# Two-block transformer on one core: taking the attention heads' transposes, row maxima and exponentials one step apart instead of in pairs

## The chip, the core and the metric

The program runs on one NeuronCore of a Trainium2 chip. Its engines each work through their own instruction list in order and wait for one another through semaphores: TensorE (PE, with its weight loads shown as PEld), VectorE (DVE), ScalarE (ACT), GpSimd (POOL) and SyncE (SP), which here only issues DMAs. The metric is the device time of one execution in microseconds (us). The kernel before was timed three times: 2710.66, 2724.81 and 2713.64 us, median 2713.64. The profiled execution is the one of 2710.66 us.

## The reference

Eight images of 512 tokens by 128 channels pass through two blocks. All values are float32.

```python
# block 0, each of 8 images
h = layernorm(x) * (1 + ca) + sa
x = x + ga * L0_attn(h)          # 16-head linear attention (elu+1), proj, MLP 128-512-128 with gelu
h = layernorm(x) * (1 + cb) + sb
x = x + gb * L0_ffn(h)           # 8 experts, all used: silu(x@Wg) * (x@Wu) @ Wd, summed
# block 1
h = layernorm(x) * (1 + ca) + sa
x = x + ga * L1_attn(h)          # 8-head causal softmax attention, rank-one bias on the scores
h = layernorm(x) * (1 + cb) + sb
x = x + gb * L1_ffn(h)           # 16 heads of 64, below
# L1_ffn
scores = (x@Wq * 64**-0.5) @ (x@Wk).T            # per head, 512 x 512
probs  = softmax(scores)
v      = sum over the 2 best of 8 experts (gate x@Ws) of sigmoid(gate) * (x@Wv[e])
attn   = probs @ v
out    = sum over heads and the 2 best of 8 output experts (gate x@Wd) of attn @ Wo[e]
```

The change lies in the last of these, the 16-head attention: per image four query tiles of 128 tokens by 16 heads, so 64 "heads" m = 0 to 63, each a 128x512 score tile.

## The kernel before, in words

Each engine runs one Python-written list of stages. `schedule` interleaves two lists: behind each mark of the main stage it writes as many marks of the stages beside it as keep the two in proportion. A mark is where a stage's generator yields. For image b the long stages are

- "experts": the eight experts, 32 marks, beside which run attention 0 and the LayerNorms of the image after, the values of L1_ffn (POOL products, DVE reductions) and the finish of the image before;
- "heads" of image b-1, one step k per mark, beside which run attention 1 of image b ("attn1"), its gates and its key and value projections ("early").

The last image's heads have nothing beside them. So the program holds eight heads stages: six alike (images 0 to 5, beside attn1 and the rest of the next image), one that also has values beside it (image 6), and one alone (image 7).

`HEAD_STEPS` is the list of steps of a heads stage: 64 head steps and, ahead of some even ones, extra steps (queries, back, mixed, result) that use one PSUM bank between them and the turned probabilities. Every image has one order for each engine. For an even head x (the odd step behind it does less):

- PE, L1123: the scores of x and x+1 into banks S0 and S1 (images 0 to 6; four banks in the last image), each on 64 of the 128 rows of the array. Scores of x wait until the exponential of x-2 has read its bank (x-4 in the last image).
- PE, L1154: probabilities times values for the pair three and four steps back (16 matmul records); it waits for `pT_r`, the copies of its turned probabilities.
- PE, L827 with pr: `turned_at` gives a pair of heads to transpose. `pair_at(k, 2)` makes it heads k-3 and k-2 of an odd step k, that is, the pair before the pair of the last scores, one step after them.
- DVE, L1679: the row maximum (negated) of x and x+1, both in the even step.
- ACT, L1329: the exponential of x and x+1, both in the even step, each with a row sum.
- ACT, L1342: every second pair, the copy oaT of a finished group of four heads.
- ACT, L1345: the copies prT of the two transposed tiles, both in the odd step. prT has three buffers.

Attention 1 beside it works in pairs too, with two banks F0 and F2 and no second set: scores (L985, with the causal mask L987), maxima (DVE L1561), exponentials (ACT L1256), transposes (PE L827 with arena), copies (ACT L1250), and only then the next scores. It is one chain through four engines; what fills its waits is whatever each engine's list has between two of its marks.

## Time and profile before

| what | value |
|---|---|
| profiled execution, device time | 2710.66 us |
| its span | 2708.9 us |
| mean granted TensorE clock | 0.941 |
| PE matmul busy | 2336.6 us, 86% |
| DVE busy | 1477.4 us, 55% |
| ACT busy | 1361.3 us, 50% |
| POOL busy | 808.3 us, 30% |
| DMA | 101.15 MB, mean 37 GB/s |

The shares are averages over stages with different limits. Matmul records overlap, since a matmul is issued while the one before it drains: the time that a group of matmuls costs PE is read from its start to the start of the next group, not from its length. A float32 matmul shows as two records. In a timeline row "x8" is eight records run one behind the other, and the bracket at the end is the engine's idle time ahead of the row and who ended it.

### The profile page before, as it was taken

To read this page: it belongs to the slowest core of one execution; us is meant where nothing else is said; L and a number is where in the kernel's file an instruction comes from. 1 tells how busy PE (TensorE), PEld (TensorE's weight loads), DVE (VectorE), ACT (ScalarE), POOL (GpSimd) and SP (SyncE) were. 2 spreads that over 40 slices of the span, in tenths; PEclk is the share of its full clock that TensorE was granted. 3 is DMA by queue.
4 is the path that set the end of the run, shared out by engine and by line. 5 is a ranking of instruction groups with operands and counts; after the bars stand their busy time and mean duration, and the time that the engine had idled before them with its cause. 6 is when DMAs were issued, how large, how long until landed. Compare 5 with 4: busy or idle time off the path is not lost. (4 is left out here: it accounts for less than half of the span.)

```text
span 2708.9 us, 41424 instructions
## 1 busy us (share of the span) xinstructions
PE 2336.6 (86%) x15724; PEld 1371.4 (51%) x15724; DVE 1477.4 (55%) x2621; ACT 1361.3 (50%) x2944; POOL 808.3 (30%) x373
## 2 busy tenths in 40 slices
PE   3797698998979898898989989898989988898697
PEld 2343344665446544565446644465445653465465
DVE  4332576446744577446754568445763457547743
ACT  0334343764456534764447634666347641574374
POOL 1000284004810167003730058001660038104700
PEclk7895798999999999999989999999999999998698
DMA  2010020003101130002200121011300022001111
GB/s 84 30 50 29 4 63 12 17 24 90 48 1 32 48 75 24 17 17 79 56 13 17 52 62 48 1 33 47 76 23 17 17 72 67 1 17 36 25 32 36
DMA packets 210689, 101.15 MB, mean 37 GB/s; under 512 B 137367, under 2 KB 189620, under 8 KB 210492
## 3 DMA queue, kind: packets, MB, share of 16 engines
q1 hardware_dynamic: 205052, 95.74, 13.0%
q10 hardware_dynamic: 5440, 2.75, 0.4%
q8 instruction: 127, 2.08, 0.3%
q14 instruction: 70, 0.57, 0.1%
HBM read 77.48 MB, written 20.99 MB: 36 GB/s over the span
## 5 line engine op out<-in xcount | busy, mean ns | idle before, releaser
L812 POOL TENSOR_TENSOR prod<-pv,mixv 128x1024 f32<-128x1024 f32 x218 | 644.8, 2994 | 137.2 <-DVE vals L1642 118.1
L1329 ACT ACTIVATE pr<-bank,nmax 128x512 f32<-128x512 f32 x512 | 347.1, 683 | 369.8 <-DVE nmax L1679 369.5
L1679 DVE TENSOR_REDUCE nmax<-bank 128x1 f32<-128x512 f32 x512 | 329.0, 684 | 340.6 <-PE bank L1123 337.5
L752 POOL TENSOR_TENSOR rstd<-vareps,minus_half 128x4 f32<-128x4 f32 x48 | 54.9, 1143 | 1391.3 <-DVE vareps L1433 1391.3
L1227 ACT ACTIVATE arena<-bank 128x512 f32<-128x512 f32 x256 | 152.9, 597 | 418.4 <-PE bank L945 393.8
L1642 DVE TENSOR_REDUCE vals<-prod 128x128 f32<-128x1024 f32 x224 | 269.2, 1209 | 68.1 <-POOL prod L812 67.9
L945 PE MATMUL bank<-h1T,Wg 128*128 128x512 f32 x512 | 270.2, 610 | 33.0 <-ACT arena L1227 15.5
L1154 PEld LDWEIGHTS bank<-prT,vals 128*64 128x64 f32 x3584 | 200.4, 141 | 185.2 <-issue 169.7
L827 PE MATMUL bank<-ident,pr 128*128 128x128 f32 x2048 | 285.5, 283 | 7.7 <-ACT prT L1345 5.4
L1530 DVE TENSOR_TENSOR arena<-bank,arena 128x512 f32<-128x512 f32 x256 | 175.3, 685 | 210.6 <-PE bank L948 105.0
L1345 ACT ACTIVATE prT<-bank 128x512 f32<-128x512 f32 x512 | 279.5, 605 | 20.2 <-PE bank L827 19.9
L953 PE MATMUL bank<-arena,Wd 128*128 128x512 f32 x512 | 264.8, 601 | 19.9 <-DVE arena L1530 19.9
L948 PE MATMUL bank<-h1T,Wu 128*128 128x512 f32 x512 | 269.0, 607 | 11.4 <-DVE arena L1530 11.4
L1561 DVE TENSOR_REDUCE nmax<-bank 128x1 f32<-128x128 f32 (+3 forms) x256 | 113.8, 486 | 291.0 <-PE bank L987 290.9
L1154 PE MATMUL bank<-prT,vals 128*64 128x128 f32 x3584 | 255.4, 286 | 6.2 <-ACT prT L1345 5.6
L827 PEld LDWEIGHTS bank<-ident,pr 128*128 128x128 f32 x2048 | 229.1, 144 | 60.7 <-issue 57.4
L1256 ACT ACTIVATE arena<-bank,nmax 128x128 f32<-128x128 f32 (+3 forms) x256 | 121.8, 526 | 133.7 <-DVE nmax L1561 133.4
L953 PEld LDWEIGHTS bank<-arena,Wd 128*128 128x128 f32 x512 | 97.5, 192 | 146.7 <-issue 118.9
L948 PEld LDWEIGHTS bank<-h1T,Wu 128*128 128x128 f32 x512 | 98.7, 194 | 140.0 <-issue 114.7
L1123 PE MATMUL bank<-keys_even,qs 64*128 64x512 f32 x512 | 158.8, 681 | 6.8 <-ACT pr L1329 6.8
L985 PE MATMUL bank<-arena,attT 32*128 32x512 f32 (+3 forms) x512 | 111.6, 514 | 52.3 <-ACT arena L1250 51.1
L1123 PE MATMUL bank<-keys_odd,qs 64*128 64x512 f32 x512 | 154.5, 673 | 0.0
(239 smaller groups left out, 2943.4 us busy)
## 6 DMA issues: line engine op xcount, KB each, us to landing
Wg<-in_L_ffn_Wg SPq DMA_DIRECT2D x64, 256.0 KB, 2.7
Wu<-in_L_ffn_Wu SPq DMA_DIRECT2D x64, 256.0 KB, 3.1
Wd<-in_L_ffn_Wd SPq DMA_DIRECT2D x64, 256.0 KB, 3.7
out_rows<-on SPq DMA_DIRECT2D x32, 512.0 KB, 2.6
onR<-out_rows SPq DMA_DIRECT2D x32, 512.0 KB, 4.1
xin<-in_L_attn_x SPq DMA_DIRECT2D x8, 256.0 KB, 5.4
mask_rows<-masko SPq DMA_DIRECT2D x8, 256.0 KB, 4.3
maskR<-mask_rows SPq DMA_DIRECT2D x8, 256.0 KB, 7.2
```

Source lines behind the costliest of these rows:

```text
L812: g.tensor_tensor(*value_piece(n), ALU.mult).then_inc(vprod_r[0], 1)
L827: last = pe.transpose(dst[:, i * P:(i + 1) * P], src(i), ident[:, :])
L945: pe.matmul(F0[:, :], Wg[:, e % 2, j * P:(j + 1) * P], hbT[:, :], start=True, stop=True).then_inc(gu_g[0], 1)
L948: pe.matmul((F2, F3)[n % 2][:, :], Wu[:, e % 2, j * P:(j + 1) * P], hbT[:, :], start=True, stop=True).then_inc(gu_u[0], 1)
L953: pe.matmul(F1[:, :], Wd[:, e % 2, j, :], act[:, m % 3, :], start=(m == 0), stop=(m == n_all - 1)).then_inc(down_ps[0], 1)
L1123: pe.matmul(S[(x + odd) % len(S)][:, :], qs[half, j % 3, r, :], keys[half, p, :], start=True, stop=True).then_inc(s_ps[0], 1)
L1154: last = pe.matmul(OB[DS * odd:DS * odd + DS, at:at + P], vals[:, j, h - 1 + odd, :], prT[:, (m - 1 + odd) % 3, j * P:(j + 1) * P], start= ...
L1329: s.activation(pr[:, m % NPR, :], S[m % len(S)][:, :], ACT.Exp, bias=nmax[:, m % NPR:m % NPR + 1], accum_out=den[:, i % 2, h:h + 1]).then_ ...
L1345: s.activation(prT[:, m % 3, :], probs_bank(b, m)[:, :], ACT.Copy).then_inc(pT_r[0], 1)
L1530: v.tensor_tensor(act[:, n % 3, :], (F2, F3)[n % 2][:, :], silu[:, n % 2, :], ALU.mult).then_inc(act_r[0], 1)
L1642: v.tensor_reduce(vals[:, i, HQ * q:HQ * q + HQ, :], prod[:, m % NPROD, :].rearrange("p (h d e) -> p h d e", h=HQ, e=NE), X_AXIS, ALU.add) ...
L1679: v.tensor_reduce(nmax[:, n % NPR:n % NPR + 1], S[n % len(S)][:, :], X_AXIS, ALU.max, negate=True).then_inc(nmax_r[0], 1)
```

## The change

`turned_at` gives heads k-2 and k-1 in an even step k, where it gave k-3 and k-2 in an odd one. These are the same two heads, one step earlier. On ACT the copies prT no longer follow `turned_at`: each step copies its own one, head k-2. The exponential and the row maximum are likewise taken one per step: head x in step x, where the even step had both. What is computed, the number of instructions and the banks and buffers stay the same.

```diff
-def pair_at(k, lag):
-
-    m = HEAD_OF[k] - lag
-    return (m - 1, m) if m % 2 and 0 <= m < N2 else ()
-
-
 def turned_at(k):
 
-    return pair_at(k, 2)
+    m = HEAD_OF[k] - 2
+    return (m, m + 1) if m % 2 == 0 and 0 <= m < N2 else ()
...
# ACT, in steps()
-                    for m in (x, x + 1) if kind == "head" and x % 2 == 0 else ():
-                        wait(s, nmax_r, b, m + 1)
-                        if m >= NPR:
-                            wait(s, p_T, b, m - NPR + 1)
+                    if kind == "head":
+                        wait(s, nmax_r, b, x + 1)
+                        if x >= NPR:
+                            wait(s, p_T, b, x - NPR + 1)
...
-                    for m in turned_at(k):
+                    m = lagging(k, 2)
+                    if m is not None:
                         wait(s, p_T, b, m + 1)
                         s.activation(prT[:, m % 3, :], probs_bank(b, m)[:, :], ACT.Copy).then_inc(pT_r[0], 1)
...
# DVE, in steps()
-                    for n in (m, m + 1) if kind == "head" and m % 2 == 0 else ():
-                        wait(v, s_ps, b, n + 1)
-                        if n >= NPR:
-                            wait(v, pr_r, b, n - NPR + 1)
+                    if kind == "head":
+                        wait(v, s_ps, b, m + 1)
+                        if m >= NPR:
+                            wait(v, pr_r, b, m - NPR + 1)
```

Line numbers of the changed kernel are 4 or 5 lower than before. On TensorE, in a step of image 6's heads stage with attention 1 beside it, the list of before reads so (from one pair of scores, L1123, to the next; "ident,pr" are the heads' transposes, "ident,arena" those of attention 1, L985 and L987 its scores):

```order
L1123 MATMUL bank<-keys_even,qs 128x512 x2
L1154 MATMUL bank<-prT,vals 64x128 x8
L985 MATMUL bank<-arena,attT 128x384 x2
L987 MATMUL bank<-causal_bf,ident_bf 128x128 x2
L1007 MATMUL bank<-ident,o1T 128x128 x2
L827 MATMUL bank<-ident,pr 128x128 x8
L827 MATMUL bank<-ident,arena 128x128 x6
```

The same stretch of TensorE's list in the changed kernel:

```order
L1118 MATMUL bank<-keys_even,qs 128x512 x2
L1149 MATMUL bank<-prT,vals 64x128 x8
L822 MATMUL bank<-ident,pr 128x128 x8
L980 MATMUL bank<-arena,attT 128x384 x2
L982 MATMUL bank<-causal_bf,ident_bf 128x128 x2
L1002 MATMUL bank<-ident,o1T 128x128 x2
L822 MATMUL bank<-ident,arena 128x128 x6
```

The eight transposes of the heads stood between attention 1's scores and its transposes; now they stand ahead of its scores. ScalarE's list at the same place, before (pr,den are the heads' exponentials, "arena<-bank,nmax" those of attention 1, "arena<-bank" its copies):

```order
L1329 ACTIVATE pr,den<-bank,nmax 128x512 x2
L1256 ACTIVATE arena<-bank,nmax 128x384 x2
L1345 ACTIVATE prT<-bank 128x512 x2
L1250 ACTIVATE arena<-bank 128x384 x2
L1329 ACTIVATE pr,den<-bank,nmax 128x512 x2
```

and of the change:

```order
L1324 ACTIVATE pr,den<-bank,nmax 128x512
L1341 ACTIVATE prT<-bank 128x512
L1251 ACTIVATE arena<-bank,nmax 128x384 x2
L1324 ACTIVATE pr,den<-bank,nmax 128x512
L1341 ACTIVATE prT<-bank 128x512
L1245 ACTIVATE arena<-bank 128x384 x2
L1324 ACTIVATE pr,den<-bank,nmax 128x512
```

The second exponential of the pair has moved behind attention 1's exponentials, and a copy prT stands between the two. In the last image, where nothing stands beside, ScalarE's list of before reads for two pairs:

```order
L1329 ACTIVATE pr,den<-bank,nmax 128x512 x2
L1345 ACTIVATE prT<-bank 128x512 x2
L1329 ACTIVATE pr,den<-bank,nmax 128x512 x2
L1342 ACTIVATE oaT<-bank 128x256
L1345 ACTIVATE prT<-bank 128x512 x2
L1321 ACTIVATE qs<-bank 128x512
```

and of the change:

```order
L1324 ACTIVATE pr,den<-bank,nmax 128x512
L1341 ACTIVATE prT<-bank 128x512
L1324 ACTIVATE pr,den<-bank,nmax 128x512
L1341 ACTIVATE prT<-bank 128x512
L1324 ACTIVATE pr,den<-bank,nmax 128x512
L1341 ACTIVATE prT<-bank 128x512
L1324 ACTIVATE pr,den<-bank,nmax 128x512
L1337 ACTIVATE oaT<-bank 128x256
L1341 ACTIVATE prT<-bank 128x512
L1316 ACTIVATE qs<-bank 128x512
```

Two exponentials and then two copies have become exponential, copy, exponential, copy. TensorE's and VectorE's lists in the last image hold the same instructions in the same order in both kernels.

## Rows read from the trace of the kernel before

**Rows 1.** Busy time by stretch (us, count), granted clock (PEclk), DMA share, GB/s

```profile
1694.90:1883.80 188.90, 167.59 (x1538) 108.86 (x1538) 88.15 (x176) 122.51 (x298) 9.35 (x7) 0.98 0.10 29
2320.60:2475.80 155.20, 138.04 (x1249) 89.00 (x1245) 72.36 (x141) 101.46 (x243) 12.93 (x9) 0.99 0.06 17
2475.80:2564.40 88.60, 58.40 (x438) 41.92 (x438) 75.62 (x68) 26.09 (x63) 72.91 (x22) 0.70 0.13 29
2564.40:2681.90 117.50, 111.77 (x1122) 77.77 (x1122) 49.03 (x81) 82.94 (x207) 1.27 (x1) 0.99 0.11 30
```

**Rows 2.** Longest of PE's waits from 1694.9 to 1883.8 (us, times, longest)

```profile
PE bank L985 <- ACT arena L1250: 6.7, 10, 1.2
```

**Rows 3.** Timeline of the last image (start, length, engine, line), PE, DVE and ACT

```profile
2618.98 1.13 PE L1123 MATMUL bank<-keys_odd,qs 64*128 64x512 f32 x4
...
2620.04 1.09 PE L1154 MATMUL bank<-prT,arena 128*64 128x128 f32 x16
2620.14 1.29 DVE L1679 TENSOR_REDUCE nmax<-bank 128x1 f32<-128x512 f32 x2 [0.29 <-PE bank L1123]
2620.87 0.69 ACT L1329 ACTIVATE pr<-bank,nmax 128x512 f32<-128x512 f32 x1 [1.12 <-DVE nmax L1679]
...
2621.07 1.09 PE L827 MATMUL bank<-ident,pr 128*128 128x128 f32 x8
...
2622.09 1.13 PE L1123 MATMUL bank<-keys_odd,qs 64*128 64x512 f32 x4
...
2622.21 0.38 ACT L1342 ACTIVATE oaT<-bank 128x256 f32<-128x256 f32 x1
2622.47 1.09 ACT L1345 ACTIVATE prT<-bank 128x512 f32<-128x512 f32 x2
...
2623.70 1.09 PE L1154 MATMUL bank<-prT,arena 128*64 128x128 f32 x16 [0.49 <-ACT prT L1345]
```

**Rows 4.** Timeline of image 6's heads: attention 1's scores, heads' transposes, its transposes

```profile
2371.62 1.13 PE L1123 MATMUL bank<-keys_even,qs 64*128 64x512 f32 x4
...
2373.70 0.92 PE L985 MATMUL bank<-arena,attT 32*128 32x384 f32 x4
...
2374.81 1.02 DVE L1561 TENSOR_REDUCE nmax<-bank 128x1 f32<-128x384 f32 x2 [0.75 <-PE bank L987]
2374.89 1.04 PE L827 MATMUL bank<-ident,pr 128*128 128x128 f32 x8
2375.41 1.05 ACT L1256 ACTIVATE arena<-bank,nmax 128x384 f32<-128x384 f32 x2 [0.46 <-DVE nmax L1561]
...
2376.04 1.02 PE L827 MATMUL bank<-ident,arena 128*128 128x128 f32 x6
...
2376.99 1.13 PE L1123 MATMUL bank<-keys_even,qs 64*128 64x512 f32 x4
```

**Rows 5.** Timeline of image 5's heads: attention 1's transposes, its copies, its next scores

```profile
2067.65 0.88 PE L827 MATMUL bank<-ident,arena 128*128 128x128 f32 x6
2068.36 1.04 PE L827 MATMUL bank<-ident,pr 128*128 128x128 f32 x8
...
2068.80 0.86 ACT L1250 ACTIVATE arena<-bank 128x384 f32<-128x384 f32 x2
...
2069.72 0.91 PE L985 MATMUL bank<-arena,attT 32*128 32x384 f32 x4 [0.32 <-ACT arena L1250]
```

**Rows 6.** VectorE's timeline where a heads stage begins (image 4)

```profile
1702.14 1.29 DVE L1679 TENSOR_REDUCE nmax<-bank 128x1 f32<-128x512 f32 x2 [1.31 <-PE bank L1123]
1703.35 0.86 DVE L1425 BATCH_NORM_STATS2 stats<-h_odd 128x6 f32<-128x128 f32 x4
...
1705.96 1.24 DVE L1440 TENSOR_SCALAR nrm_o<-h_odd,mv,rstd 128x128 f32<-128x128 f32 x4 [1.13 <-POOL rstd L752]
...
1711.95 1.41 DVE L1548 TENSOR_SCALAR arena<-bank,parity 128x512 f32<-128x512 f32 x2 [1.66 <-PE bank L969]
```

**Rows 7.** VectorE's timeline beside the key projections of image 5

```profile
1848.73 1.21 DVE L1600 TENSOR_REDUCE pick<-arena 128x128 f32<-128x1024 f32 x1
```

## The prediction on record

> **What bounds the kernel now.** I read the page's busy shares first: PE 86%, DVE 55%, ACT 50%. Then I cut the span into its stages with the view of busy time by stretch. In a heads stage beside attention 1 (189 us from its first scores to its last, six alike) PE is busy for 168 us at a granted clock of 0.98 [rows 1]: 21 us are idle in all. The last image's heads are tighter still, 112 of 118 us. Only the stretch from 2475.8 to 2564.4, where DVE is busy for 76 of 89 us with the values beside it, is not PE's. So in eight heads stages the order of PE's list nearly sets the time. There is little idle time to win, and each new wait of PE adds its whole length. The waits by releaser then say on whom PE waits in such a stage: most of all attention 1's scores on the ACT copy that frees their bank, ten times, 6.7 us [rows 2].
>
> Last I read timelines. Without anything beside it, a pair of heads costs PE 1.06 us for the scores (2618.98 to 2620.04), 1.03 for probabilities times values, 1.02 for the transposes: 3.11 a pair [rows 3]. DVE's maxima begin 1.16 behind the scores, ACT's exponentials 0.73 later, the two of them take 1.34, oaT 0.26, the two copies prT 1.09; then PE goes on, 0.14 after the copies' end. With the oaT copy that chain is too long for 3.11, and PE waits 0.49: value matmuls stand 3.66 apart there (2620.04 to 2623.70), and 3.11 to 3.6 in other pairs. I take 3.35 as the mean.
>
> **The change part by part.** It adds and removes no instruction; every term is a wait. All sums are made against the profiled execution, 2710.66 us with a span of 2708.9; it is 3.0 below the median of the three runs.
>
> (A) *Attention 1's scores, then heads' transposes, then its transposes.* Before, the heads' transposes stood between attention 1's scores and its transposes and so filled the time in which DVE takes the maxima and ACT the exponentials [rows 4]: scores at 2373.70, maxima 1.11 later, exponentials 0.60 after those, its transposes 0.63 after that, next heads' scores 0.95 after them. Now the heads' transposes come first. Counting from the heads' scores: value matmuls 1.06, transposes 2.09, attention 1's scores 3.11, maxima 4.22, exponentials 4.82, its transposes 5.45, next scores 6.40, against 5.37 measured (2371.62 to 2376.99). That is 1.03 more. The second exponential adds a little: its maximum now stands behind attention 1's maxima (4.22 + 1.02 + 0.65 = 5.9) and it behind attention 1's exponentials, so it ends at about 6.6, and the second score tile, which needs its bank, waits 0.2. I take 1.2 (bounds 0.6, where another extra step fills the gap, and 1.6, where ACT has more in line). The order lists of both kernels show three such steps in each of the six alike stages and seven in image 6's: 25 x 1.2 = 30 us (15 to 40).
>
> (B) *Attention 1's transposes, then heads' transposes, then its scores.* Here the heads' transposes covered the copies [rows 5]: its transposes at 2067.65, copies 2068.80 to 2069.66, scores at 2069.72 after a wait of 0.32. Now the heads' transposes are first, and its own start 1.02 later, at 2068.67. Six records are 0.7 of PE; the first three end at 2069.0, the copies follow at about 2069.15 and take 0.86, so its scores come at 2070.1: 0.35 later. I take 0.3 (0 to 0.45); four such steps in six stages and two in image 6: 26 x 0.3 = 8 us (0 to 12).
>
> (C) *Start of a heads stage.* The LayerNorm ahead of attention 1 holds PE there. DVE had two maxima (1.29) ahead of its statistics [rows 6], now one; the second falls into the gap of 1.13 in which DVE waits for POOL's rstd anyway. The same happens one step earlier with the result of the experts. That is 0.6 twice, a gain of 1.2 a stage, in seven: -8 us (-10 to 0).
>
> (D) *The next step.* Attention 1's projections now stand behind the heads' transposes, 1.02 later, and the second maximum behind L1548's two operations (1.41), which wait for them [rows 6]. Before, that maximum began 0.65 + 1.66 ahead of L1548; so it is late by 0.65 + 1.66 + 1.02 + 1.41 = 4.7. Its exponential had some 2.5 to spare (it ended 3.3 after the scores, by the lengths of rows 3; the next scores came 3.1 + 2.6 after them, 2.6 being the three groups of projections at about 0.87). The next second score tile, and the value matmuls behind it, are late by 2.2. Six stages (image 6 has another order): 13 us (4 to 20).
>
> (E) *Steps where PE's list keeps its order.* ACT's second copy prT now follows exponential, copy, exponential. The first copy has to wait for the first transposes, and the pair's copies end about 0.35 later (worked out under G). Where attention 1's exponentials or copies stand behind them and PE waits for those, it costs that; three steps in six stages: 18 x 0.33 = 6 us (0 to 12).
>
> (F) *The rest of a heads stage, beside gates and projections.* Three things: pairs with nothing long beside them fall under the loop of G; the second maximum gets behind a gate operation in some four steps (1.21 [rows 7]), or behind attention 1's last divisions, which delays the exponential and the value matmuls one step on by up to 1; and two key or value projections that stood ahead of the heads' transposes (0.86 each by the halves of a 1.7 group) now stand behind, so that ACT's copies of them come between the pair's copies. Step by step I get 0.7, 1.0, 0.5, 1.0 and 0.5, together 3.7 a stage, 22 us in six (5 to 35), and 1 in image 6's. The DVE-bound stretch there [rows 1] I put at nothing: DVE has the same work, and a maximum that comes later finds its scores ready. If that cover fails it is one maximum, 0.65, in each of some twelve steps, 8 us, inside the range.
>
> (G) *The last image.* Only ACT's order changes. A loop closes that was not there: value matmuls (1.03), the first head's half of the transposes (0.51), 0.1 until ACT sees it, copy (0.6), exponential (0.67 and 0.1 for the row sum), with every second pair oaT (0.26), copy (0.6), 0.14, next value matmuls: 3.75 or 4.01, mean 3.88, against 3.35 [rows 3]. Eleven pairs have no extra step: 11 x 0.53 = 6; seven have the short one (0.43): about 0.2 each, 1.5; where a long extra step fills PE nothing. 8 us (0 to 14).
>
> Sum: 30 + 8 - 8 + 13 + 6 + 22 + 1 + 8 = 80 us, 2710.7 + 80 = 2791 us. With all low ends the terms give 14 (2725), with all high ends 134 (2845).
>
> **The rivals.**
>
> *Faster.* The finer alternation could free the chain instead of lengthening it: copy and exponential of one head follow each other at once, the heads' transposes no longer wait behind attention 1's, and PE finds the prT copies done. For it: the start of a stage does get shorter (C), and 6.7 us a stage are waits of attention 1's scores on ACT [rows 2], which an earlier copy could take away. Against it: in every step read, attention 1's copies come later, not earlier, and its maxima are not what gets ahead. Price: -1.2 x 7 and half of those waits, 3.4 x 7: 2711 - 32 = 2679 us. It decides if the waits of L985 shrink by 1 us a stage or more. The Trainium skill ("Perfetto Trace Analysis", Optimization Strategy) advises interleaving regimes whose most-contended engines differ; by that rule spreading exponentials among other work would speak for this case. Rows 4 show the reverse for PE's own list, where the change takes an interleaving away.
>
> *No change.* Each step's lateness could be taken up by the next step's waits: PE is idle for 21 us a stage, and if A to F only move them, about 2713 us remain. Against it: those waits stand at other places (LayerNorm, the prologue), and a late step has nothing behind it that could be skipped.
>
> *Much slower.* New pauses of 1 us in every third step could let TensorE's clock fall. The stretch in which PE was busy for 58 of 89 us had a granted clock of 0.70, those with 89% and 95% busy had 0.99 [rows 1]. In the changed stages PE would be busy for 168 of some 200 us, 84%. If the clock came to 0.93, the 168 us would grow by 5%, 8 a stage, 59 in seven: 2850 us. The Trainium skill ("TensorE: Matmul & The Clock Gate", HAM oscillation) describes just such bursts with pauses, in which the array falls back to half clock. The pauses of 1.2 us that the trace already has stand at a clock of 0.98 to 0.99, which speaks against it here.
>
> That the change does nothing can be left out: the lists differ as shown.
>
> **How the numbers follow.** Forecast (2791) 0.74; much slower 0.10; no change 0.08; faster 0.08. Within 0.5% (14 us), which is about what a measurement of this kernel can tell from no change, lies the third case: 0.08; faster 0.08; slower 0.84. The range goes from the sum of the low ends, 2725, to the much slower case, 2850. It leaves out the faster case, most of no change and the far side of the much slower one.
>
> **What would show it right or wrong.** In the trace after, PE's waits in a heads stage should grow from 21 to about 32 us, with the largest new rows for attention 1's transposes on its exponentials (A) and its scores on its copies (B); a stage should last 10 to 12 us longer. The last image's heads, 117.5 us before, should take 125, its pairs without extras 3.75 to 4.0. The experts stages and the DVE-bound stretch should not move. The forecast is wrong if the waits of L985 shrink, if PE's busy time in a stage grows at a lower clock, or if the lateness of steps A and D shows but the stage keeps its length.

## The result, and the profile after

| | before | changed |
|---|---|---|
| median of the runs beside each other | 2712.15 us (2708.44 to 2724.81) | 2794.92 us (2791.95 to 2800.89) |
| profiled execution | 2710.66 us | 2791.24 us |
| its span, mean granted clock | 2708.9 us, 0.941 | 2789.5 us, 0.931 |

The ratio is 1.03, with a 95% interval of 1.0261 to 1.0339: slower by 80.6 us in the profiled executions. 2791 was forecast. The sum came out; several of its terms did not, and this part is mostly about those.

From the page of the changed kernel, the busy times of the engines:

```profile
PE 2402.2 (86%) x15724; PEld 1394.2 (50%) x15724; DVE 1492.0 (53%) x2621; ACT 1392.8 (50%) x2944; POOL 794.4 (28%) x373
```

PE has the same instructions and is busy for 65.6 us more. Part of that is the clock: the mean granted clock fell from 0.941 to 0.931, which is about 385 us at the lower of two levels instead of 320, and since half the work is done in them, 33 us lost. Part is the score tiles: in 61 pairs instead of 20 the second tile began more than 0.6 us behind the first and not beside it, and PE was busy with scores for 363 us instead of 313. By stretch, in the changed kernel (columns as in [rows 1], first three stretches):

```profile
1730.40:1930.60 200.20, 178.86 (x1537) 113.79 (x1536) 89.03 (x176) 126.12 (x298) 10.34 (x8) 0.94 0.09 27
2371.30:2548.40 177.10, 154.83 (x1257) 97.13 (x1254) 74.48 (x144) 105.45 (x247) 13.17 (x9) 0.93 0.05 14
2548.40:2643.30 94.90, 60.75 (x438) 41.00 (x438) 87.20 (x69) 26.73 (x64) 63.79 (x22) 0.71 0.11 27
```

Against [rows 1] a stage of images 0 to 5 grew from 188.9 to 200.2 us, while its idle time stayed at 21.3 (200.2 less 178.9) and its clock fell from 0.98 to 0.94. Image 6's stage can't be read from the second rows alone, since that of [rows 1] begins 4.7 us into it: from its first scores (2315.9 before, 2371.0 after) it grew by 17.3 us ahead of the DVE-bound stretch, 159.9 to 177.1, and by 6.3 in it, where DVE's busy time rose from 75.6 to 87.2 with one instruction more. The last image grew by 2.9 (table below).

I then cut each heads stage into its pairs, from the start of one pair's scores to the next pair's, and took the difference to before. Pairs 0 to 30 of images 0 to 5, image 6 and the last image, in us, for all kernels of this study:

| kernel | images 0 to 5 | image 6 | last image |
|---|---|---|---|
| before | 191.0 191.6 190.2 194.1 189.0 192.4 | 211.8 | 117.5 |
| changed | 198.0 200.3 201.0 195.8 200.2 198.4 | 235.7 | 120.4 |
| e1, PE's order alone | 203.5 203.1 202.1 201.9 202.0 201.9 | 221.6 | 117.9 |
| e2, exponentials and maxima alone | 198.6 196.8 197.4 195.9 196.9 199.4 | 227.0 | 118.8 |
| e3, all but the maxima | 197.3 198.6 197.7 202.3 198.0 197.9 | 223.6 | 120.5 |
| e5, changed, with filling | 195.8 196.3 197.7 196.7 196.1 195.9 | 236.3 | 120.7 |
| e6, before, with filling | 191.4 193.9 190.4 194.3 191.8 190.5 | 217.1 | 117.7 |
| e7, change in pairs 29 and 30 | 188.1 188.2 187.1 188.5 187.1 188.5 | 212.3 | 118.2 |
| e8, change in chosen pairs | 187.1 186.2 187.5 186.2 187.5 186.2 | 210.8 | 120.7 |
| e9, exponentials alone | 191.3 194.3 190.4 194.3 191.7 194.4 | 214.8 | 118.2 |
| e10, maxima together in image 6 | 198.0 200.3 202.8 197.4 197.9 197.6 | 229.2 | 120.1 |
| e11, reduction ahead of product | 200.0 195.8 200.2 195.7 199.0 198.4 | 230.8 | 120.7 |

The stretch ahead of the first heads stage, which no edit touches, differs between these profiled executions by up to 11 us. The last pairs and experts stages vary too, by -2.1 to +8.2 us in all against before in four kernels that keep their order there (e4, e6, e7, e8). That scatter is in every total; stages are the finer measure, though not free of it: pair 2 of images 0 to 5 took either 5.8 us or 7.1 to 7.6, also in kernels that leave it as it was, and the last image took 120.7 us in e8, whose edit does not reach it.

**Where the 80.6 us are.** Images 0 to 5 +45.4 (pairs 0 to 30), the last pairs and the experts +9.0, image 6 +23.9, from the last image's first scores to the end +2.0, the start +0.3: 80.6. The +9.0 lie about as high as the scatter just named reaches, so no run shows them to be the change's. By pair, in images 0 to 5: pairs 4, 6 and 11 (steps of kind A) +20.7; 5, 7, 8 and 9 (kind B) +23.1; 0 and 1 (C) -7.3; 2 and 3 (D) +12.7, which is -5.0 and +17.7; 13 and 14 (E) +2.7; 17 to 28 (F) +18.6; and 29 and 30, which no step of the prediction had, -25.9. The -5.0 of pair 2 are scatter: e7, whose edit begins at pair 29, shows -4.6 there.

### The profile page after: what moved, and what is told of

Read it like the earlier page. It is cut to its first block, busy times and chain, and to the rows that moved or that the text cites. A ratio compares the mean times of both kernels' runs of the same rounds, so it can differ in the third digit from the quotient of the medians.

```text
span 2789.5 us, 41424 instructions
## 1 busy us (share of the span) xinstructions
PE 2402.2 (86%) x15724; PEld 1394.2 (50%) x15724; DVE 1492.0 (53%) x2621; ACT 1392.8 (50%) x2944; POOL 794.4 (28%) x373
## 4 chain that ended last, share of the span: by engine, by line
PE 57%; DVE 9%; issue 8%; ACT 8%; POOL 4%; DMA 1%; ACTq 0%; DVEq 0%; SPq 0%; POOLq 0%
PE bank L822 9%; PE bank L1118 9%; PE bank L1149 8%; PE bank L940 5%; PE bank L943 5%; PE bank L948 4%; POOL prod L807 3%; PE bank L980 3%; ACT pr L1324 2%; PE bank L1130 2%; DVE nmax L1675 2%; ACT prT L1341 2%; PE bank L1040 2%; ACT arena L1245 1%; PE bank L1107 1%
## 5 line engine op out<-in xcount | busy, mean ns | idle before, releaser
L807 POOL TENSOR_TENSOR prod<-pv,mixv 128x1024 f32<-128x1024 f32 x218 | 636.3, 2953 | 155.9 <-DVE vals L1638 119.8
L1675 DVE TENSOR_REDUCE nmax<-bank 128x1 f32<-128x512 f32 x512 | 339.8, 685 | 360.1 <-PE bank L1118 357.0
L1341 ACT ACTIVATE prT<-bank 128x512 f32<-128x512 f32 x512 | 306.4, 599 | 111.0 <-PE bank L822 94.8
L822 PE MATMUL bank<-ident,pr 128*128 128x128 f32 x2048 | 293.1, 287 | 10.5 <-ACT prT L1341 5.5
L1149 PEld LDWEIGHTS bank<-prT,vals 128*64 128x64 f32 x3584 | 206.5, 145 | 189.7 <-issue 155.5
L1526 DVE TENSOR_TENSOR arena<-bank,arena 128x512 f32<-128x512 f32 x256 | 175.3, 686 | 212.3 <-ACT arena L1222 109.2
L1149 PE MATMUL bank<-prT,vals 128*64 128x128 f32 x3584 | 263.2, 293 | 4.6 <-ACT prT L1341 4.6
L822 PEld LDWEIGHTS bank<-ident,pr 128*128 128x128 f32 x2048 | 229.2, 145 | 69.0 <-issue 61.4
L1118 PE MATMUL bank<-keys_even,qs 64*128 64x512 f32 x512 | 191.6, 710 | 18.3 <-ACT pr L1324 18.3
L1118 PE MATMUL bank<-keys_odd,qs 64*128 64x512 f32 x512 | 171.2, 672 | 5.1 <-ACT pr L1324 5.1
```

The lines of the kernel that those rows point to most:

```text
L807: g.tensor_tensor(*value_piece(n), ALU.mult).then_inc(vprod_r[0], 1)
L822: last = pe.transpose(dst[:, i * P:(i + 1) * P], src(i), ident[:, :])
L1118: pe.matmul(S[(x + odd) % len(S)][:, :], qs[half, j % 3, r, :], keys[half, p, :], start=True, stop=True).then_inc(s_ps[0], 1)
L1149: last = pe.matmul(OB[DS * odd:DS * odd + DS, at:at + P], vals[:, j, h - 1 + odd, :], prT[:, (m - 1 + odd) % 3, j * P:(j + 1) * P], start= ...
L1341: s.activation(prT[:, m % 3, :], probs_bank(b, m)[:, :], ACT.Copy).then_inc(pT_r[0], 1)
L1675: v.tensor_reduce(nmax[:, m % NPR:m % NPR + 1], S[m % len(S)][:, :], X_AXIS, ALU.max, negate=True).then_inc(nmax_r[0], 1)
```

## The experiments

### The parts of the change

**e1** keeps exponentials and maxima paired and moves only PE's transposes (and ACT's two copies with them) to the even step:

```diff
-    m = HEAD_OF[k] - lag
-    return (m - 1, m) if m % 2 and 0 <= m < N2 else ()
+    m = HEAD_OF[k] - 2
+    return (m, m + 1) if m % 2 == 0 and 0 <= m < N2 else ()
```

> TensorE's part alone: the heads' transposes one step earlier, ScalarE's two prT copies with them in the even step, exponentials and row maxima in pairs as before. Theory P (TensorE's order is what costs: attention 1's chain of scores, maxima, exponentials and transposes loses its cover): the steps with attention 1's scores ahead of its transposes cost about 1.0 us each and those the other way round up to 1.4 us, because both copies now stand ahead of attention 1's copies on ScalarE: 2750 to 2780 us. Theory S (splitting maxima and exponentials is what costs, TensorE's order is harmless): 2705 to 2720 us. Last image: as before, 117.5 us, by both.

Measured: 2785.05 us, ratio 1.0235 (1.0195 to 1.0275), just above the range of Theory P and far from Theory S. **e2** does the opposite: one exponential and one maximum a step, PE and the copies as before:

```diff
-                    for m in (x, x + 1) if kind == "head" and x % 2 == 0 else ():
+                    for m in (x,) if kind == "head" else ():      # ACT
...
-                    for n in (m, m + 1) if kind == "head" and m % 2 == 0 else ():
+                    for n in (m,) if kind == "head" else ():      # DVE
```

> Maxima and exponentials one per step, TensorE's order and the two prT copies in the odd step as before. Theory P: attention 1 keeps its cover; what is late is the second exponential where attention 1's or a gate operation stands ahead of it: +10 to +30 us, 2722 to 2742. Theory S: most of the 80 us, 2770 to 2795. In the last image the order of the lists is E, E, oaT, p, p as before, so its heads keep 117.5 us by both.

Measured: 2771.99 us, ratio 1.0183 (1.0143 to 1.0224): the range of Theory S, not of P. **e3** is the whole change with DVE's two maxima left in the even step.

> The changed kernel with the two row maxima back in the even step. Theory P: what depends on the second maximum goes: at the fourth pair of a heads stage (value matmuls 3.1 us behind the scores in the changed kernel instead of 1.1) about 2 us a stage, and at the two pairs beside the gates about 1.5; the 1.2 us gained at the stage's start and the 2.5 to 3.8 us gained at the pair with the late result are lost again if they come from VectorE: 2785 to 2800 us. Theory S: 2740 or less, since the split maxima are the cause.

Measured: 2776.07 us, ratio 1.0216 (1.0159 to 1.0273), between the ranges of both theories. **e4** is the change in the last image alone (each of the four places asks `is_last(b)`).

> The whole change in the last image only. The prediction's step G says +8 us (2720). The trace of the changed kernel read pair by pair says +2 to +3 us (2714 to 2716), since the loop through ScalarE lengthens only every second pair without an extra step, by 0.2.

Measured: 2721.17 us, ratio 1.0 (0.9975 to 1.0024); the last image took 120.4 us against 117.5, as expected. It stands pair by pair in the trace, 0.2 or 0.4 us in the same ten pairs as in the changed kernel, and is too small to show in the time of the whole program.

**e9** is one exponential a step alone.

> Only ScalarE's exponentials one per step; row maxima in pairs, TensorE's order and the prT copies as before. It parts the loss of maxima and exponentials (both split, TensorE as before: ratio 1.018) in two. If the maxima behind VectorE's values and gate operations are what costs, most of it goes here: image 6 from +15 us to +3 or less, the pair beside the gates (+1.4) to 0, 2725 to 2740 us. If it is ScalarE's own queue, the second exponential behind attention 1's exponentials and copies, the loss stays: 2755 to 2770 us.

Measured: 2728.37 us, ratio 1.0054 (1.0037 to 1.007). Of the 1.8% of e2 the exponentials alone give 0.5; image 6 grew by 3.0 in place of 15.2 and pair 28 by 0 in place of 1.4, as the first of the two readings said.

What the five say: neither theory holds by itself. Each of the two parts costs most of the whole alone, and they don't add. In images 0 to 5 PE's order alone (e1) cost 66 us, more than the whole change with its 45. In e1 pairs 4 and 6 grew by 0.5 to 1.6, pairs 5, 7 and 9 by 1.9 to 2.6. The second of these is not the wait alone: in image 4 of e1 the granted clock was 0.77 in pair 5, 0.80 in pair 7 and 0.84 in pair 9, where before had 1.00 in pairs 5 and 7; and pair 9 grew by only 0.3 in the changed kernel. How late a step of A or B is thus depends on ACT's order too. Pair 11, a step of A, grew by 0.4 in e1, by 0.7 in e9, by 0.8 in e2 and by 1.3 in the changed kernel, so the exponentials are the larger part there.

The split maxima cost little in images 0 to 5 where the rest of the change is in place (43.5 in e3, 45.4 with them) and 29 where it is not (8.1 in e9, 36.7 in e2). In image 6 they cost 12 us both times (23.9 against 11.8, 15.2 against 3.0).

Pair 3, the step of D, grew by 2.3 to 3.8 in the changed kernel, by 0 in e1, by 0.2 in e9, by 0.9 in e2 and by 1.6 to 1.8 in e3. So D is for the most part the second exponential together with PE's order, each of which costs next to nothing there alone; the second maximum adds 0.7. The changed kernel there, timeline of PE, DVE and ACT:

```profile
1747.87 1.12 PE L1118 MATMUL bank<-keys_even,qs 64*128 64x512 f32 x2
1747.97 0.60 ACT L1233 ACTIVATE v<-bank 128x512 f32<-128x512 f32 x1 [1.15 <-PE bank L966]
1749.13 0.69 ACT L1324 ACTIVATE pr<-bank,nmax 128x512 f32<-128x512 f32 x1 [0.56 <-DVE nmax L1675]
1749.96 1.12 PE L1118 MATMUL bank<-keys_even,qs 64*128 64x512 f32 x2 [0.97 <-ACT pr L1324]
1751.01 1.09 PE L1149 MATMUL bank<-prT,vals 128*64 128x128 f32 x16
```

The second exponential (1749.13) stands behind attention 1's projections copied by ACT, and the second score tile waits for it. There is a price beside the wait: two score tiles on the two halves of the array start 1.06 apart from what follows when they run together [rows 3], and here each takes its own 1.05 (1749.96 to 1751.01).

### The clock

**e5** is the changed kernel with five more transposes of PE into an unused part of a bank, ahead of attention 1's waits where that bank is free; **e6** puts the same into the kernel before. They change no result.

```diff
+            def keep_busy(count):
+                for _ in range(count if out_bank["free"] else 0):
+                    pe.transpose(OB[:, 2 * P:3 * P], ident[:, :], ident[:, :])
...
+                        if n < 2 * H1 and sum(b) >= 1:
+                            keep_busy(5)
                         wait(pe, p1T_r, b, n)
...
+                    if n < 2 * H1 and n % 2 and sum(b) >= 1:
+                        keep_busy(5)
                     for m in (n - 1, n) if n < N1 and n % 2 else ():
                         wait(pe, p1_r, b, m + 1)
```

> The changed kernel with five extra 128x128 transposes of the identity (about 0.64 us, into columns that nothing reads) ahead of each wait of attention 1's first 16 heads in which the bank is free: the fifth and seventh pair of a heads stage and some in image 6. Theory C (the clock): the sixth pair's +1.7 to +2.4 us and the eighth pair's +2.2 (in three of six stages) are TensorE at 1.2 GHz after the pauses of the pair ahead; with the pauses filled both fall to +0.3 and the time at the lower clock inside the heads stages falls from about 170 us to about 110; the fillers cost up to 1 us a stage where there is no pause: 2770 to 2788 us against 2795. Theory W (those pairs wait for another engine): they keep their lengths and the fillers are added: 2795 to 2805.

> Control: the same fillers in the kernel before. By both theories there is next to no time at the lower clock to win back beside attention 1, so the fillers cost what does not fit into its pauses, 0.5 to 3 us a stage: 2715 to 2735 us.

Measured: e5 2785.52 us, ratio 1.0254 (1.0227 to 1.028); e6 2727.65 us, ratio 1.0032 (1.0017 to 1.0046). The clock is read best by pair. Pairs 3 to 7 of image 4 before, in turn (columns as in [rows 1]):

```profile
1713.60:1720.60 7.00, 5.92 (x53) 4.06 (x52) 1.78 (x5) 5.15 (x14) 0.00 (x0) 1.00 0.01 2
1720.60:1728.30 7.70, 5.53 (x55) 3.42 (x54) 2.61 (x8) 4.36 (x16) 0.00 (x0) 1.00 0.00 1
1728.30:1732.80 4.50, 4.18 (x40) 2.60 (x36) 1.43 (x3) 3.26 (x11) 0.00 (x0) 1.00 0.00 0
1732.80:1741.90 9.10, 7.26 (x66) 4.46 (x64) 3.80 (x9) 5.83 (x16) 0.00 (x0) 1.00 0.01 2
1741.90:1747.30 5.40, 5.08 (x57) 3.28 (x56) 2.64 (x7) 4.21 (x12) 0.00 (x0) 1.00 0.00 0
```

the same five of the changed kernel:

```profile
1748.10:1757.40 9.30, 7.03 (x52) 4.34 (x53) 3.03 (x8) 6.08 (x16) 0.00 (x0) 1.00 0.01 2
1757.40:1766.30 8.90, 6.30 (x54) 3.73 (x54) 2.52 (x8) 5.14 (x16) 0.00 (x0) 0.86 0.00 1
1766.30:1773.10 6.80, 6.38 (x38) 3.87 (x40) 1.51 (x3) 3.06 (x10) 0.00 (x0) 0.69 0.00 0
1773.10:1783.60 10.50, 8.05 (x64) 4.80 (x64) 4.10 (x10) 6.30 (x17) 0.00 (x0) 0.87 0.01 2
1783.60:1791.20 7.60, 7.07 (x56) 4.35 (x56) 2.28 (x6) 4.40 (x13) 0.00 (x0) 0.73 0.00 0
```

and four of them in e5, pairs 4 to 7:

```profile
1756.60:1765.50 8.90, 7.83 (x75) 5.57 (x73) 2.57 (x8) 4.76 (x15) 0.00 (x0) 1.00 0.01 3
1765.50:1770.20 4.70, 4.27 (x42) 2.67 (x38) 1.47 (x3) 3.33 (x11) 0.00 (x0) 1.00 0.00 0
1770.20:1780.30 10.10, 9.34 (x83) 6.56 (x82) 3.71 (x9) 6.28 (x17) 0.00 (x0) 1.00 0.01 2
1780.30:1785.90 5.60, 5.07 (x56) 3.23 (x54) 2.63 (x7) 4.32 (x12) 0.00 (x0) 1.00 0.00 0
```

A granted clock of 0.69 is a mix of the two levels, 2.4 GHz for a part of the time and 1.2 GHz for the rest. Before, PE worked through all five at 1.00. In the changed kernel it was idle for 2.3 us of pair 3 and 2.6 of pair 4 (1.1 and 2.2 before); the lower level came at the end of pair 4 and took most of pair 5, which lasted 6.8 us instead of 4.5 though its idle time was 0.4. After the pauses of pair 6 it came again, in pair 7. With the idle places filled, in e5, all stayed at 1.00 and pair 4 kept its 8.9 us: pair 5 took 0.1 us more than before in five of six stages (1.7 to 2.4 without the filling), pair 7 0.2 in all (2.2 in three). Time at the lower level in the seven stages with attention 1: 103 us before, 171 in the changed kernel, 107 in e5, and 211 in e1, where the clock is a larger part of the loss than in the changed kernel. The six alike stages were 30.2 us over before with the filling, 45.4 without: 15 us of the change are the clock. The totals alone would not show it, as the intervals of e5 (1.0227 to 1.028) and of the changed kernel (1.0261 to 1.0339) overlap, and image 6 gained nothing by the filling (236.3 against 235.7). The Trainium skill ("TensorE: Matmul & The Clock Gate", HAM oscillation) describes the clock swinging between its two levels in a kernel whose bursts of matmuls are parted by waits for a DMA; by that rule the added pauses should cost matmul time beyond their own length, and here they did, 15 us against 30. The filling paid in the changed kernel only: it added some time of its own, pair 8 grew by 0.8, and in the kernel before it was a loss of 0.3%.

### Where the change gained

In pair 29 the result's matmuls wait for the bank of a turned head. Before, timeline of PE, DVE and ACT, the scores being at 1871.65:

```profile
1871.74 3.15 DVE L1440 TENSOR_SCALAR nrm_o<-h_even,mv,rstd 128x128 f32<-128x128 f32 x4 [0.90 <-POOL rstd L752]
1874.81 1.27 DVE L1679 TENSOR_REDUCE nmax<-bank 128x1 f32<-128x512 f32 x2
...
1876.86 0.38 ACT L1342 ACTIVATE oaT<-bank 128x256 f32<-128x256 f32 x1
1877.12 1.09 ACT L1345 ACTIVATE prT<-bank 128x512 f32<-128x512 f32 x2
1877.78 1.16 PE L1141 MATMUL bank<-WoG,ymT 128*128 128x128 f32 x8 [2.95 <-ACT prT L1345]
```

and in the changed kernel, the scores at 1921.07:

```profile
1919.64 3.15 DVE L1436 TENSOR_SCALAR nrm_o<-h_even,mv,rstd 128x128 f32<-128x128 f32 x4
1922.71 1.27 DVE L1675 TENSOR_REDUCE nmax<-bank 128x1 f32<-128x512 f32 x2
...
1923.43 0.69 ACT L1324 ACTIVATE pr<-bank,nmax 128x512 f32<-128x512 f32 x1 [1.64 <-DVE nmax L1675]
1924.10 0.59 ACT L1341 ACTIVATE prT<-bank 128x512 f32<-128x512 f32 x1
1924.74 1.16 PE L1136 MATMUL bank<-WoG,ymT 128*128 128x128 f32 x8 [0.50 <-ACT prT L1341]
```

With two exponentials and oaT ahead of the first copy, PE waited 2.95; with exponential, copy in turn it waits 0.50. But ACT's order is the smaller part of this. The maxima also began 1.64 us behind the scores in place of 3.16, since LayerNorm's `nrm_o` on DVE, ahead of them in the list, began 1.43 ahead of the scores in place of 0.09 behind them. The same wait of PE in the other kernels, alike in all six stages:

| kernel | wait (us) |
|---|---|
| before | 2.95 |
| e9, exponentials alone | 2.95 |
| e1, PE's order and the paired copies | 2.7 |
| e7, the change in pairs 29 and 30 | 2.0 |
| e3, all but the maxima | 1.86 |
| e2, exponentials and maxima | 0.97 |
| changed | 0.50 |

The change's order in these two pairs gives 0.9 (e7). The other 1.5 come only with the change in the pairs ahead, and most of that with the maxima: they are 1.36 between e3 and the changed kernel and 1.98 between e9 and e2. This is the rival "faster", true at one place in 32. **e7** uses the change's order in pairs 29 and 30 of images 0 to 5 alone; **e8** in pairs 0, 1, 18, 20, 22, 29, 30 of those and 0, 19, 21, 22 of image 6, the pairs that had got shorter. Each of the four places of the change asks:

```diff
+def one_each(b, k):
+    return HEAD_OF[k] >= 0 and HEAD_OF[k] // 2 in ((0, 1, 18, 20, 22, 29, 30) if sum(b) < NB - 2 else (0, 19, 21, 22) if sum(b) == NB - 2 else ())
```

> The kernel before, with the changed order (TensorE, ScalarE and VectorE) only in the last two full pairs (30 and 31 of 32) of the heads stages of images 0 to 5. Theory R: the result step there needs the bank of the first transposed head alone, and its copy came behind two exponentials, oaT; one exponential and then the copy frees the bank 2.5 to 3.8 us earlier: -3 and -1 us a stage, -20 to -25 us in six, about 2690 us. Rival: the gain in the changed kernel came from stages that had slipped against VectorE's and POOL's work, then nothing here: 2705 to 2718.

> The changed order only in the pairs that got shorter in the changed kernel: pairs 1, 2, 19, 21, 23, 30 and 31 of images 0 to 5, pairs 1, 20, 22 and 23 of image 6, the last image as before. If a pair's length depends on its own order, the gains add: -1.1 -1.0 -4.5 a stage and -2.5 in image 6, about -40 us, 2672. If the gains were repayments of the waits of the pair ahead (pairs 19, 21 and 23 follow lengthened ones), only those of pairs 30 and 31 and the first two remain: 2680 to 2690.

Measured: e7 2709.52 us, ratio 0.9974 (0.9946 to 1.0002), which is not clear of no change and lies in the range of the rival. Its trace has pairs 29 and 30 shorter by 16.9 us in the six stages, where the changed kernel had 25.9: some 9 us of that gain need the pairs ahead. e8 2692.07 us, ratio 0.9893 (0.9865 to 0.9922), close above the second range of its expectation and 20 us short of the first. It beats both kernels: 1.1% under the kernel before and, by the two ratios, about 4% under the changed one. In its stages pairs 0 and 1 keep their -7.4 us, 18, 20 and 22 keep -6.8, as in the changed kernel; these gains belong to the order in those pairs. Pairs 29 and 30 keep 12.1 of 25.9, so half of that gain was tied to what stood ahead. Another 4.7 us of the stages' 27.6 are pair 2, which the edit leaves alone.

### VectorE's products in image 6

That stage grew by 23.9 us where 9 had been forecast, 6.7 of it in pairs 24 to 30, which DVE bounds. e3 had no loss there (-1.1) and e9 neither (0.0), e2 had 5.4, so it hangs on the maxima. Those pairs before, by stretch and by DVE's instructions (line, count, busy us and mean ns, idle before):

```profile
2475.80:2527.70 51.90, 38.21 (x278) 25.64 (x278) 49.40 (x44) 20.62 (x51) 45.34 (x15) 0.77 0.07 21
```

```profile
L1642 DVE TENSOR_REDUCE arena<-prod 128x128 f32<-128x1024 f32 x19 | 22.6, 1206 | 1.6 <-POOL prod L812 1.6
L1634 DVE TENSOR_TENSOR prod<-pv,mixv 128x1024 f32<-128x1024 f32 x7 | 18.1, 2590 | 0.0
L1679 DVE TENSOR_REDUCE nmax<-bank 128x1 f32<-128x512 f32 x14 | 9.0, 681 | 1.3 <-PE bank L1123 1.2
```

and in the changed kernel, in the same two views:

```profile
2548.20:2606.70 58.50, 41.35 (x276) 25.75 (x277) 55.96 (x45) 20.42 (x50) 40.31 (x15) 0.74 0.07 19
```

```profile
L1630 DVE TENSOR_TENSOR prod<-pv,mixv 128x1024 f32<-128x1024 f32 x7 | 26.8, 3824 | 0.0
L1638 DVE TENSOR_REDUCE arena<-prod 128x128 f32<-128x1024 f32 x19 | 22.8, 1208 | 2.2 <-POOL prod L807 2.2
L1675 DVE TENSOR_REDUCE nmax<-bank 128x1 f32<-128x512 f32 x15 | 10.2, 681 | 1.4 <-PE bank L1118 1.3
```

Each maximum and reduction takes what it took; the seven products take 3.82 us instead of 2.59, 8.7 together. DVE and POOL of the changed kernel on one time axis show why:

```profile
2579.21 0.68 DVE L1675 TENSOR_REDUCE nmax<-bank 128x1 f32<-128x512 f32 x1
2579.80 4.13 DVE L1630 TENSOR_TENSOR prod<-pv,mixv 128x1024 f32<-128x1024 f32 x1
...
2579.43 2.79 POOL L807 TENSOR_TENSOR prod<-pv,mixv 128x1024 f32<-128x1024 f32 x1 [2.35 <-DVE arena L1638]
2585.20 5.68 POOL L807 TENSOR_TENSOR prod<-pv,mixv 128x1024 f32<-128x1024 f32 x2 [2.98 <-DVE arena L1638]
```

and before, where DVE came first:

```profile
2505.31 1.91 DVE L1634 TENSOR_TENSOR prod<-pv,mixv 128x1024 f32<-128x1024 f32 x1
...
2505.53 14.22 POOL L812 TENSOR_TENSOR prod<-pv,mixv 128x1024 f32<-128x1024 f32 x4 [2.35 <-DVE arena L1642]
```

POOL's product began at 2579.43 and ended at 2582.22; DVE's, begun 0.37 later, ended at 2583.93, 1.71 after POOL's end. It had stood for 2.42 us and then done its work, and POOL then idled for 2.98 until DVE's next reduction. Before, DVE's product began 0.22 ahead of POOL's and took 1.91, and POOL's took 3.56 each (14.22 over 4) instead of 2.8. Whoever starts second waits out the first. In the changed kernel all 38 of VectorE's products began while one of GpSimd's ran, and 36 of them ended 1.6 to 1.9 us behind its end, however much of it had been left. The Trainium skill ("SBUF — State Buffer", Who interferes with whom) says the same: a VectorE instruction with two SBUF inputs and a GpSimd one that reads SBUF exclude each other for the whole instruction, and the order of issue decides who blocks. The trace agrees, with 1.91 against 4.13 for one product.

Two runs test this. **e10** is the changed kernel with the maxima together in image 6's stage alone (DVE's part asks `sum(b) != NB - 2`). **e11** leaves the maxima split, and instead moves DVE's own product behind its reduction, for the last image's values:

```diff
                 for n in range(NQ * NT + 1):
-                    if n in values_v(b):
+                    if n in values_v(b) and not is_last(b):
                         ...  # the product of piece n
                     if n >= 1:
                         ...  # the reduction of piece n - 1
+                    if n in values_v(b) and is_last(b):
+                        ...  # the product of piece n
```

The expectations of these runs name 4.03 and 2.39 us for the products and 58.3 of 58.6 us busy; those were read from a stretch that begins 11 us later. For the pairs themselves 3.82, 2.59 and 55.96 of 58.5 hold, as above.

> The whole change, but in image 6's heads stage alone the two row maxima of a pair stay together in the even step. In the changed kernel's pairs 24 to 30 of that stage the seven VectorE products of 128x1024 took 4.03 us in the mean (2.39 before), each starting 0.4 us after one of GpSimd's and running 1.7 us past its end; VectorE was busy for 58.3 of 58.6 us. Collision theory: split maxima only shift VectorE's list so that its products start just behind GpSimd's; with the maxima together they are back at 2.4 us, pairs 24 to 30 take 51 us instead of 58.6, and image 6's pairs 0 to 30 about 224 (235.7 in the changed kernel); images 0 to 5 stay at 196 to 201 each, total about 2779 (2791 less 12). Rival (the second maximum costs by itself, as an instruction that waits later in its list): products stay near 4.0 and the stretch near 57.

> The whole change with split maxima everywhere, but for the last image's values VectorE takes the reduction of the piece before ahead of its own product instead of behind it; the work and the maxima are as in the changed kernel. Collision theory: the product now starts one reduction (1.13 us) later, while GpSimd's product of 2.8 us, started by the reduction before, has 2.4 - 1.1 = 1.3 us left; so it takes about 3.0 us instead of 4.03, GpSimd's next product starts earlier, and pairs 24 to 30 shorten from 58.6 to about 51 to 54. Total about 2785. Rival (the split maximum costs by itself): the stretch stays at 58 and the total at 2791.

Measured: e10 2780.39 us, ratio 1.0221 (1.0187 to 1.0254); pairs 24 to 30 took 50.8 us (51 expected), the products 2.61 us each; the stage took 229.2 (224 expected), as its loss ahead of pair 24 stayed, at 18.6 us. e11 2802.55 us, ratio 1.0307 (1.0271 to 1.0343); the same pairs took 54.4 us (51 to 54 expected), with products of 3.09 (3.0 expected). The products' row by line, of e11:

```profile
L1654 DVE TENSOR_TENSOR prod<-pv,mixv 128x1024 f32<-128x1024 f32 x6 | 18.6, 3094 | 0.0
```

So the place of VectorE's product against GpSimd's sets its length. With the maxima split the stretch was still 3.6 us longer than in e10, and its products, 0.5 us longer each, make up most of that; no further cost of the split maximum shows. The total of e11 did not show the gain: 2785 was expected, and the ratio is that of the changed kernel. In the profiled execution (2791.22 us, the fastest of its runs) the first heads stage began 7.4 us later than the changed kernel's, which is within the scatter of the untouched stretch, and pair 31 of image 6 was 3.5 us longer, which gave back most of the 4.9 that the stage had won. **e12** puts the same swap into e8's kernel, where most products were already well placed.

> The kernel with the change's order in the chosen pairs alone (2692 us), with the last image's reduction ahead of the product as well. There VectorE's seven products take 2.38 us in the mean in the stretch, because most start ahead of GpSimd's; moved by one reduction they may meet GpSimd's products in another phase. Collision theory: the mean goes anywhere between 1.9 and 4.1 and the stretch (52 us) follows it by 7 times the difference, -3 to +8 us; I take +0 to +4, 2692 to 2696. Rival (order of the maxima decides): stretch stays at 52, 2692.

Measured: 2700.37 us, ratio 0.9916 (0.989 to 0.9942), some us above the 2692 to 2696 that were taken; products of 3.34 against 2.58 in e8, pairs 24 to 30 in 56.2 us against 52.0. The same edit that helped in one kernel hurts in the other, by about 7 x 0.76 = 5.3 us of product time and 4.2 of the stretch. That is a reading of the traces: the intervals of the two ratios overlap.

## Why the prediction was right and where it was wrong

**A, attention 1's scores ahead of the heads' transposes: right in size, and in cause for pairs 4 and 6.** 1.2 a step was taken; pair 4 measured +1.2 (+0.6 in image 3), pair 11 +1.3, pair 6 +0.6 or +1.4; over the six stages 20.7 against 21.6. In pair 11 the uncovered wait is the smaller part: PE's order alone gave 0.4 there (e1) and the exponentials alone 0.7 (e9), of which the prediction had 0.2. A step in the changed kernel, to be held against [rows 4]:

```profile
2436.58 1.09 PE L822 MATMUL bank<-ident,pr 128*128 128x128 f32 x8
2437.60 0.91 PE L980 MATMUL bank<-arena,attT 32*128 32x384 f32 x4
...
2439.30 1.05 ACT L1251 ACTIVATE arena<-bank,nmax 128x384 f32<-128x384 f32 x2 [1.44 <-DVE nmax L1557]
2439.94 1.02 PE L822 MATMUL bank<-ident,arena 128*128 128x128 f32 x6 [0.98 <-ACT arena L1251]
```

The bare wait of 0.98 for the exponentials is the one that the transposes had covered.

**B, its copies uncovered: right as a wait, mis-sized as a step.** 0.3 each was taken. Pairs 8 and 9, and 7 in three stages, measured 0.2 to 0.3, 7.2 being forecast for the six stages. Pair 5 and the other half of pair 7 ran at the lower clock behind the pauses of pairs 4 and 6, and the group came to 23.1; with the filling of e5 it came to 10. The step that failed is the sentence, in the rival "much slower", that pauses of 1.2 us stood at a clock of 0.98 to 0.99: that was a mean over a stage whose pauses stood apart, and it says nothing of pauses in successive steps. That rival was sized at 59 us; its mechanism cost 15 in the six stages, and the forecast had it at none.

**C, the start of a stage: right**, -7.3 against -7.2 for six stages. With the maxima together (e3) pair 0 loses its gain (+0.9 for -3.2); pair 1 gains in e3 (-1.4) and in the changed kernel (-4.1) but grows in e2 (+6.6), so there it takes PE's order as well.

**D: inside its bounds, and wrong in part in its cause.** Pair 3 measured 17.7 against 13; the 12.7 of pairs 2 and 3 together owe their closeness to the scatter of pair 2. The maximum was named as what is late; e3, with the maxima together, keeps 1.6 to 1.8 us of the 2.3 or more.

**E:** 2.7 against 6, inside its bounds. Whether the copies were less late or PE did not wait for them, no run tests.

**F: right for pairs 17 to 28**, 18.6 against 22, **and it missed pairs 29 and 30.** The working asked of every step what comes later, never whose first copy comes earlier. The 25.9 us gained there, together with what the forecast had too much of in G (6), E and F (3 each) and A (1), nearly equal what it lacked: 15.9 in B, 15 in image 6 and the 9.0 of the last pairs and the experts, which were not to move. That is why the sum came out; 80.6 against 80 is luck.

**Image 6: wrong.** A, B, C and F gave 9 for it and 23.9 came. The time at half clock doubled, from 27 to 54 us (pairs 3 to 11 grew by 14.7). And the DVE-bound stretch was put at nothing, "DVE has the same work": 6.7, of which the cause is the collision above. The prediction's price for the failing cover, one maximum a step, 8 us, was near in size by accident and names the wrong mechanism. Of the rest of image 6's loss I read no further cause; in e10 17.4 remain.

**G, the last image: the loop is there, mis-sized.** The changed kernel, to be held against [rows 3]:

```profile
2667.37 1.09 PE L1149 MATMUL bank<-prT,arena 128*64 128x128 f32 x16
...
2669.09 0.60 ACT L1341 ACTIVATE prT<-bank 128x512 f32<-128x512 f32 x1
2669.58 0.68 ACT L1324 ACTIVATE pr<-bank,nmax 128x512 f32<-128x512 f32 x1
...
2670.51 0.61 ACT L1341 ACTIVATE prT<-bank 128x512 f32<-128x512 f32 x1
2671.26 1.09 PE L1149 MATMUL bank<-prT,arena 128*64 128x128 f32 x16 [0.71 <-ACT prT L1341]
```

Value matmuls stand 3.89 apart across oaT (4.01 forecast) and 3.53 without it (3.75; 2671.26 to 2674.79). Against before that is +0.2 and +0.4 a pair, in ten of the 31 pairs: 2.9 us against 8 (the prediction's own terms, 6 and 1.5, give 7.5). The exponential follows the first copy after 0.49, where 0.6 was taken, and the second copy starts 0.67 after the exponential, where 0.77 was (2673.47 to 2674.14): 0.21 less, 3.54. Before, the pairs without an extra step had been at 3.11 and 3.66.

**The test that was set.** Waits of PE in a stage were to grow from 21 to 32 us. They stayed at 21.3, and the busy time grew by 11.3 at a lower clock (0.98 to 0.94), which the prediction had itself named as what would make it wrong. Its total stood; this part of its reasons did not. New waits there were, but as many went: over the six stages PE's idle time grew by 30 us in pairs 2 to 28 and fell by 12 in pairs 0 and 1 and by 16 in 29 and 30. Attention 1's waits grew as said, from [rows 2] to, in the changed kernel from 1730.4 to 1919.4 us:

```profile
PE bank L980 <- ACT arena L1245: 8.9, 11, 1.4
PE bank L822 <- ACT arena L1251: 3.6, 5, 1.3
```

## What to carry to other kernels

When a step's cover moves, work out its wait, then ask what the clock does behind it if the next steps pause too, and whether the shift moves two engines' large instructions onto each other. A finer alternation of two engines' work can help where something waits for the first of a pair and hurt where something waits for the second; read which of the two each step is and choose by step, as e8 did for 1.1%. Then measure the choice itself, since a pair's gain can depend on the pairs ahead of it, as in 29 and 30. A sum that comes out can hold errors of both signs: only the difference by step tells whether its terms were right.

## What the hardware showed that I had not expected

- After two pairs in which PE was idle for 2.3 and 2.6 us, in pauses of about 1 us, the clock fell to the lower level, and the pair behind had a granted clock of 0.69; 0.7 us of idle transposes at the pauses kept it at 1.00.
- A VectorE product of 1.9 us takes 4.1 when a GpSimd product of 2.8 us has started 0.4 us ahead of it; the wait is counted as VectorE's busy time. Moved behind one more reduction (1.13 us) it takes 3.01 to 3.1.
- Two score tiles on the two halves of the array cost 1.06 us together and 1.05 for the second alone, so splitting the readiness of a pair costs a whole tile.
